# The experts' rectified high and low parts start 32 bytes beyond a multiple of 64

## What was changed

An unnamed buffer of 8 floats (32 bytes) in each partition is placed ahead of h_hi, and h_hi and h_lo are then allocated without the helper, each directly behind the one before. Both have a size that is a multiple of 64 bytes, so both begin 32 bytes beyond such a multiple.

```diff
         h_sb = sb("h_sb", [P, 4, CH])
-        h_hi = sb("h_hi", [P, 2, NHT, CH], F32R)
-        h_lo = sb("h_lo", [P, 2, NHT, CH], F32R)
+        sb("half_line", [P, LINE // 8])
+        h_hi = ctx.enter_context(nc.sbuf_tensor("h_hi", [P, 2, NHT, CH], F32R))
+        h_lo = ctx.enter_context(nc.sbuf_tensor("h_lo", [P, 2, NHT, CH], F32R))
```

## The computation

```python
scores = x @ Wr + br
topk_scores, indices = jax.lax.top_k(scores, 2)
router_output = softmax(scores kept where chosen, 0 elsewhere)      # [B, T, 8]
h = jax.nn.relu(jnp.einsum('btd,edh->bteh', x, W1) + b1)            # 8 experts, 1024 hidden
expert_outputs = jnp.einsum('bteh,ehd->bted', h, W2) + b2
y = jnp.einsum('bte,bted->btd', router_output, expert_outputs)
out = layernorm(x + y)
```

## Baseline

| what | value |
|---|---|
| median of 3 runs | 1836.73 us |
| profiled execution, its time | 1841.49 us |
| profiled execution, its span | 1839.3 us |
| TensorE busy (matmul) | 1743.4 us, 95% |
| TensorE busy (weight load) | 1355.7 us, 74% |
| VectorE busy | 1268.5 us, 69% |
| GpSimd busy | 1041.6 us, 57% |
| ScalarE busy | 886.5 us, 48% |

### Its profile

The page is one execution under the profiler, slowest core; times in us unless marked ns, Lnnn a source line. Parts: engine busy times, 40 slices in busy tenths (PEclk is TensorE's granted clock), DMA queues, the critical chain, the costliest instruction groups (busy, mean ns, idle before and its releaser), DMA issues. The chain is left out here.

```text
span 1839.3 us, 34047 instructions
## 1 busy us (share of the span) xinstructions
PE 1743.4 (95%) x11512; PEld 1355.7 (74%) x11512; DVE 1268.5 (69%) x4103; ACT 886.5 (48%) x2835; POOL 1041.6 (57%) x1451
## 2 busy tenths in 40 slices
PE   7899999999999999999999879999999999999998
PEld 4665665665765755766656647999899989998998
DVE  4568868868868868777778657756655665657556
ACT  1575865856846946937847762222222132213221
POOL 2454654745745735735646547656666576648553
PEclk9899999999999999999999989999999999999999
DMA  5000000000000000000000101100110001010001
GB/s 172 7 1 7 7 4 11 1 8 7 2 8 7 2 7 7 1 7 7 2 7 1 48 1 47 52 18 1 47 47 1 31 16 47 1 47 1 1 1 46
DMA packets 24669, 33.91 MB, mean 18 GB/s; under 512 B 5104, under 2 KB 20976, under 8 KB 24368
## 3 DMA queue, kind: packets, MB, share of 16 engines
q1 hardware_dynamic: 24496, 31.73, 5.3%
HBM read 29.62 MB, written 2.10 MB: 17 GB/s over the span
## 5 line engine op out<-in xcount | busy, mean ns | idle before, releaser
L1968 POOL TENSOR_TENSOR h_lo<-h_sb,h_hi 128x512 fp32r<-128x512 f32 x256 | 362.7, 1443 | 115.0 <-DVE h_hi L2143 115.0
L2014 ACT ACTIVATE h_sb<-ps_H,b_sb 128x512 f32<-128x512 f32 x256 | 176.7, 690 | 514.3 <-PE ps_H L2182 487.8
L632 POOL TENSOR_TENSOR pr<-pr,rden 128x128 f32<-128x128 f32 (+2 forms) x768 | 307.8, 435 | 119.4 <-DVE rden L1197 119.4
L2143 DVE CAST h_hi<-h_sb 128x512 fp32r<-128x512 f32 x256 | 238.1, 945 | 133.6 <-ACT h_sb L2014 133.4
L841 ACT ACTIVATE pr<-sm,nmx 128x128 f32<-128x128 f32 (+2 forms) x768 | 311.6, 411 | 35.7 <-DVE nmx L1216 35.5
L2182 PE MATMUL ps_Y<-w_hi,h_lo 128*128 128x256 f32 x1024 | 289.8, 283 | 0.0
L2182 PE MATMUL ps_Y<-w_lo,h_hi 128*128 128x256 f32 x1024 | 289.8, 283 | 0.0
L2182 PE MATMUL ps_Y<-w_hi,h_hi 128*128 128x256 f32 x1024 | 289.8, 283 | 0.0
L667 POOL TENSOR_TENSOR pr<-pr,rden 128x256 f32<-128x256 f32 x256 | 151.1, 612 | 185.1 <-DVE rden L1197 185.1
L1208 DVE CUSTOM_DVE_ANT_0 sm<-ps_S,cmask 128x128 f32<-128x128 f32 (+2 forms) x768 | 191.5, 308 | 34.8 <-PE ps_S L1403 20.1
L2182 PE MATMUL ps_H<-x_hi,w_hi 128*128 128x512 f32 x512 | 200.4, 391 | 1.9 <-POOL w_lo L674 1.9
(11 more groups left out here) (245 smaller groups left out, 3386.5 us busy)
## 6 DMA issues: line engine op xcount, KB each, us to landing
w_raw<-in_W SPq DMA_DIRECT2D x16, 1024.0 KB, 6.2
xin<-in_x SPq DMA_DIRECT2D x8, 256.0 KB, 3.0
cin<-in_ctx SPq DMA_DIRECT2D x8, 256.0 KB, 2.6
w_kw<-in_wink SPq DMA_DIRECT2D x2, 768.0 KB, 6.5
w_ks<-in_selk SPq DMA_DIRECT2D x2, 768.0 KB, 9.9
out<-x SPq DMA_DIRECT2D x3, 512.0 KB, 3.4
b_sb<-in_b SPq DMA_DIRECT2D x1, 1024.0 KB, 4.7
w_qd<-in_dq SPq DMA_DIRECT2D x1, 576.0 KB, 4.8
```

Of the source, the lines that this page charges most:

```text
L632: last = pool.tensor_tensor(p_, p_, rden[:, h % 2, n:n + 1].to_broadcast([P, width]), ALU.mult)
L1968: pool.tensor_tensor(h_lo[:, s % 2, ht, :], h_sb[:, ht % 4, :], h_hi[:, s % 2, ht, :].bitcast(F32), ALU.subtract).then_inc(lo_sb.sem, 1)
L2014: ins = act.activation(h_sb[:, ht % 4, :], pst[plan.bank(f)][:, :], ACT.Relu, bias=b1[:, 2 * i + s // NCH, ht:ht + 1])
L2143: dve.tensor_copy(h_hi[:, s % 2, ht, :], h_sb[:, ht % 4, :]).then_inc(hi_sb.sem, 1)
```

## Expected

The prediction took TensorE, busy without a gap, to set the expert stage's time. It counted 0 us for the VectorE and GpSimd writes and 1.5 us for the 3072 loads, and predicted 1838 us, range 1834 to 1878 us.

## Timing with the edit

The edit hardly moved the run time (-0.38%).

The kernel takes 1832.31 us (median of 6 runs, 1829.80 to 1834.97) against 1839.71 us for the one before (6 runs, 1835.98 to 1841.56): ratio 0.9962, 95% interval 0.9947 to 0.9977. It is faster by 0.2 to 0.5%. The profiled execution after took 1834.97 us, with a span of 1832.8 us.

The account below looks back on a forecast made before the run.

Parts of the forecast that it names:

- TensorE sets the time in this stage: Expert stage, last 720 us or so: TensorE was said to be busy for all 300.00 us of the window.
- The passes of VectorE and GpSimd over the moved buffers cost nothing: Writes of h_hi and h_lo in the expert stage: slack of 115 us in 300, counted as 0 us.
- A part of the pitch depends on the load's address: Output matmuls: besides 256 columns (about 0.107 us), 0.012 us of each pitch was said not to depend on columns.
- the plus of 1.5 us for the new place of the loads: The 3072 loads of 128x128 from h_hi and h_lo: 1.5 us taken as their cost, giving 1838 us.
- a low end of 1834 us: Whole kernel: the fastest time in the predicted range, whose other end was 1878 us.
- A chance of 0.03 for faster by over 0.3%: Whole kernel: chance 0.03 of being faster by over 0.3%, beside 0.55 for within 0.3% and 0.42 for slower.
- The high end of the range, 1878 us: Whole kernel: the slowest time in the predicted range, whose other end was 1834 us.

Follow-up runs that it names:

- both_half: Expert weights and h_hi and h_lo all moved by 32 bytes against the kernel before the change: 1839.75 us, ratio 1.0013 (1.0002 to 1.0023).
- whole_line: h_hi and h_lo moved by 64 bytes against the kernel before the change: 1830.51 us against 1836.69 us, ratio 0.9954.

## Afterwards

### Why the prediction was wrong

**The main cause.** In the output matmuls TensorE loads a slice of h_hi or h_lo for the next matmul while it streams the weights through for the running one. The distance between matmul starts went with how far apart the two operands lie modulo 128 bytes, in the three distances tried. Before, both began at multiples of 128, and the matmuls started 120.0 ns apart; with h_hi and h_lo (h, for short) 32 bytes further it is 118.3 ns. That is 1.6 ns on 3072 matmuls, 5.0 us, less 0.7 us that the hidden matmuls behind them lose: 4.2 us of steady gain, the change's own share of a kernel that went from 1839.71 to 1832.31 us. Moving h by 64 bytes gave 117.8 ns and the kernel a ratio of 0.9954 (0.9935 to 0.9974); moving the weights by the same 64 bytes as well brought 120 ns back, with h left exactly as it stood in the kernel that had 117.8. Each of the three distances was measured with two placements, and both gave the same time for the 96 output matmuls of a step: 11.51 us twice at 0, 11.36 us twice at 32, 11.31 us twice at 64.

**TensorE sets the time in this stage, right.** It was busy for all 300.00 us of the window after as before.

**The passes of VectorE and GpSimd over the moved buffers cost nothing, right.** They took 937 and 1447 ns, against 945 and 1443, and the place that they write to was the same in kernels with output pitches of 117.8, 118.3 and 120 ns.

**A part of the pitch depends on the load's address, half right.** Beside the 256 columns an output matmul's pitch has 0.012 us by the prediction's estimate (0.013 us by the exact starts). The pitch did change, by 1.6 ns, but downwards, and by the place of both operands. That most of a recorded load is fixed the trace before shows: 192 ns for a load of 128x128 from h_hi, and 110 ns for one of 128x8 from r_hi.

**The step that failed** is the plus of 1.5 us for the new place of the loads, which made 1838 us, and a low end of 1834 us; the kernel took 1832.31 us. The 1.5 us are the author's estimate, and no run shows such a cost; what the runs showed in its place is 1.6 ns less, in the mean, on each of the 3072 output matmuls. The prediction took the place before, at a multiple of 64, for the best that a load can have, and asked only what leaving it costs. Being 32 bytes off a multiple of 64 cost nothing by itself: with weights and h both 32 bytes off (both_half) the outputs are 117.8 ns apart, as they are with both at multiples of 64 and h 64 bytes further (whole_line). How load and stream stand to each other had no place in the sum, and of the placements tried, none made the output part of a step more than 0.01 us longer than in the kernel before (11.52 us against 11.51). The trace before could not settle it: 3072 output matmuls at an even 120 ns may be the longest spacing that a placement gives as well as the shortest, and which of the two it is no trace of a single placement can say. A chance of 0.03 for faster by over 0.3%, which is what came (0.38%), rested on nothing but that assumption. The high end of the range, 1878 us, has no run behind it either; no placement tried made the output pitch longer than 120 ns in the mean.

**What stays open.** That the output pitch depends on the pair is shown (117.8 ns with h moved by 64 bytes, 120 ns with the weights moved by 64 as well); no run shows how it comes about. It is not a plain rule of 128 bytes. With h_hi 32 and h_lo 64 bytes from the weights, the 96 output matmuls took 11.40 us, more than at either distance alone. With the first buffers of the weights 128 bytes nearer to h the outputs were about back at the old pitch (11.52 us for the 96, in one part of four 11.39), but the hidden matmuls, which load the weights and stream x, were at 233 ns with the weights moved by 32 and 64 bytes, at 232 to 233 with them moved by 128, and at 227 only with them unmoved. Whether their pitch repeats over a longer distance no run tested. As x was never moved, it is also open whether the hidden matmuls go by the distance or by the weights' own place.

A gain of 7.4 us was measured in the first comparison, and the pitches explain 4.2; the ratio's interval (4.2 to 9.8 us) just reaches it. The kernel before took 1836.69 us (median) in 17 later runs, and against those the difference is 4.4 us, though the changed kernel was not timed beside them. Added up in the same way, the pitches come near the measured difference in three other kernels: 6.6 us less and 6.2 measured with h moved by 64 bytes, 2.5 us more and 3.1 measured with the weights and h moved by 32, 9.2 us more and 8.6 measured with the weights and h moved by 64. With the weights alone moved by 32 bytes they give 4.1 us more, where 6.6 was measured (4.2 to 8.8).

### What to carry to other kernels

Where TensorE is busy without a gap and loads new weights for every matmul, the place of the loaded buffer against the streamed one can be worth trying (here 2 ns of a pitch of 120): measure the distance of matmul starts for a few shifts of one buffer by 32 or 64 bytes, and keep what is shortest. What is good for one kind of matmul can be bad for another: a distance of 32 bytes that took 2 ns off the 256-column matmuls added 6 ns to the 512-column ones when it was made by moving the weights, which both use. Move the buffer that only one of them uses: h moved by 32 or 64 bytes left the hidden part of a step at 10.91 to 10.94 us.

### What the runs showed of the hardware

Pitch (mean distance of starts) of back-to-back matmuls with a 128x128 load for each, at a granted clock of 1.00, by the distance from the start of the streamed buffer to that of the loaded one (all slices themselves lie at multiples of 512 bytes within them). The first three columns are distances modulo 128 bytes; the last is one more move of the weights by 128, which modulo 128 would be the first column again:

| streamed, loaded | 0 | 32 | 64 | moved by 128 |
|---|---|---|---|---|
| 256 columns of weights, h loaded | 120.0 ns | 118.3 ns | 117.8 ns | about 120 ns |
| 512 columns of x, weights loaded | 227 ns | 233 ns | 233 ns | 232 to 233 ns |

In the lower row only the weights moved, so it may as well be a table of their own place. Both h_hi and h_lo stand at the distance given; the mixed case, 32 and 64, had 118.8 ns. These pitches are exact from step to step: 11.36 us for the output part of nearly every step after the change, while the stage begins anywhere from 1104.0 to 1111.7 us in the traces of the experiments.
